# Four transposes first, then four centring products, in each dense quarter of a graph layer

**Profiler page.** How to read it: one execution, slowest core, us unless ns; L and a number is a source line. 1 busy time by engine, 2 the same in 40 slices (tenths; PEclk the granted TensorE clock), 3 DMA queues, 4 the chain that set the end, 5 groups by cost and what they waited for, 6 DMA issues and landing times.

```text
span 926.0 us, 20692 instructions
## 1 busy us (share of the span) xinstructions
PE 796.4 (86%) x5565; PEld 612.4 (66%) x5565; DVE 839.9 (91%) x2882; ACT 777.3 (84%) x3094; POOL 653.8 (71%) x694
## 2 busy tenths in 40 slices
PE   1399998998998989989899999989999999899930
PEld 1277777776676776777677676776777767667720
DVE  6647999999999999999889999999999999999770
ACT  0259999998999999999789999999999999898660
POOL 1777788777877878877876777778778777431432
PEclk9999999999999999998789999999999999997675
DMA  2912566575566574664755575664756756545232
GB/s 72 303 50 53 168 203 223 176 236 189 183 220 208 199 239 172 215 234 167 242 192 171 192 238 187 207 244 170 240 207 198 244 174 233 200 149 200 80 127 65
DMA packets 68804, 172.85 MB, mean 187 GB/s; under 512 B 14385, under 2 KB 34516, under 8 KB 62436
## 3 DMA queue, kind: packets, MB, share of 16 engines
q1 hardware_dynamic: 49870, 135.41, 43.2%
q0 software_dynamic: 18816, 36.08, 12.6%
HBM read 96.89 MB, written 77.04 MB: 188 GB/s over the span
## 4 chain that ended last, share of the span: by engine, by line
DVE 66%; PE 13%; issue 9%; DMA 5%; ACT 3%; DVEq 1%; SPq 1%; POOL 0%; POOLq 0%; ACTq 0%
DVE bst L792 18%; DVE xo L847 18%; DVE ybuf L855 8%; DVE cjk L764 6%; DMA xin<-in_x 5%; DVE agg L879 4%; DVE oe L839 4%; PE pt L1159 3%; PE pu L1173 3%; DVE ye L963 2%; PE pt L1164 2%; ACT junk L1016 2%; PE pe_m L1197 1%; PE pe_m L1198 1%; PE pe_m L1199 1%
## 5 line engine op out<-in xcount | busy, mean ns | idle before, releaser
L482 POOL DMA_INDIRECT out<-oe,sstage x196 | 219.6, 1120 | 60.5 <-issue 60.2
L1159 PE MATMUL pt<-ident,xin 128*128 128x128 f32 x784 | 257.3, 328 | 3.1 <-issue 3.1
L477 POOL DMA_INDIRECT xd<-in_x,stage x196 | 201.3, 1027 | 59.7 <-issue 59.1
L477 POOL DMA_INDIRECT xs<-in_x,stage x196 | 205.1, 1046 | 53.3 <-issue 53.3
L1016 ACT ACTIVATE junk<-ybuf 128x128 bf16<-128x128 f32 x784 | 233.3, 305 | 1.5 <-DVE ybuf L855 1.4
L847 DVE SCALAR_TENSOR_TENSOR xo<-ybuf,rd,xin 128x128 f32<-128x128 f32 x784 | 227.6, 343 | 0.0
L1173 PE MATMUL pu<-w,ct 128*128 128x128 f32 x1568 | 225.3, 294 | 0.0
L1173 PEld LDWEIGHTS pu<-w,ct 128*128 128x128 f32 x1568 | 197.3, 201 | 6.8
L1164 PE MATMUL pt<-mt,pickb 48*128 48x128 bf16 x784 | 180.9, 231 | 0.2 <-ACT mt L989 0.2
L1016 ACT ACTIVATION_READ_ACCUMULATOR junk<-ybuf 128x1 f32 x784 | 153.4, 196 | 0.0
L792 DVE BATCH_NORM_STATS2 bst<-xin 128x6 f32<-128x256 f32 x392 | 143.2, 417 | 4.0 <-DMA xin<-in_x 3.8
(11 more groups left out here) (146 smaller groups left out, 1185.7 us busy)
## 6 DMA issues: line engine op xcount, KB each, us to landing
xin<-in_x SPq DMA_DIRECT2D x96, 512.0 KB, 4.2
out<-xo SPq DMA_DIRECT2D x48, 1024.0 KB
srow<-src_rows SPq DMA_DIRECT2D x49, 256.0 KB
edge_rows<-oe SPq DMA_DIRECT2D x49, 256.0 KB
same<-same_segment SPq DMA_DIRECT2D x49, 128.0 KB, 5.9
xs<-in_x,stage POOLq DMA_INDIRECT x196
xd<-in_x,stage POOLq DMA_INDIRECT x196, 3.6
out<-oe,sstage POOLq DMA_INDIRECT x196
```

The lines of the kernel that those rows point to most:

```text
L477: pool.indirect_dma_start(out=to, out_offset=None, in_=rows, in_offset=bass.IndirectOffsetOnAxis(ap=index, axis=0), bounds_check=limit, oo ...
L482: pool.indirect_dma_start(out=out, out_offset=bass.IndirectOffsetOnAxis(ap=index, axis=0), in_=rows, in_offset=None, bounds_check=row_limi ...
L1159: pe.matmul(pt[:, q % 2, f], xin[:, s.buf(), col * D:(col + 1) * D], ident[:], is_transpose=True, start=True, stop=False)
```

**Timings so far.**

| | before |
|---|---|
| time of the profiled execution | 927.68 us |
| its span in the profile | 926.0 us |
| mean granted TensorE clock | 0.949 of full |
| busy: TensorE, its weight loads, VectorE, ScalarE, GpSimd | 796.4, 612.4, 839.9, 777.3, 653.8 us |
| transposes of the dense rows, L1159 | 784, 257.3 us, 328 ns each |
| centring products, L1164 | 784, 180.9 us, 231 ns each |
| chain that ended last | VectorE 66%, TensorE 13% (L1159 3%, L1164 2%), issue 9%, DMA 5% |

**Task.**

```python
h = relu(layernorm(x))                       # x: 100000 x 128, f32
msg = (h[src] @ W1 + (h[src] * h[dst]) @ W2) * norm[src] * norm[dst]     # 25000 edges
h_N = segment_sum(msg, dst) + h @ W1         # norm = deg ** -0.5
y = where(h_N >= 0, h_N, 0.2 * h_N)
out = x + y / max(sqrt(sum(y * y, axis=1)), 1e-12)
```

**Modification.** In each quarter the four transposes are issued first and the four centring products after them. The bank's first transpose alone has `start=True`, and the last product alone has `stop=True`. The wait for the means (`mt_evac`) stands after the four transposes of quarter 0, where it stood after the first.

```diff
                     for t in range(4):
-                        f = slice(t * D, (t + 1) * D)
                         col = q * 4 + t
-                        pe.matmul(pt[:, q % 2, f], xin[:, s.buf(), col * D:(col + 1) * D], ident[:],
-                                  is_transpose=True, start=True, stop=False)
-
-                        if q == 0 and t == 0:
-                            pe.wait_ge(mt_evac, s(1))
-                        last = pe.matmul(pt[:, q % 2, f], pickb[:, col:col + 1].to_broadcast([3 * TD, P]), mt[:], start=False, stop=True)
+                        pe.matmul(pt[:, q % 2, t * D:(t + 1) * D], xin[:, s.buf(), col * D:(col + 1) * D], ident[:],
+                                  is_transpose=True, start=t == 0, stop=False)
+                    if q == 0:
+                        pe.wait_ge(mt_evac, s(1))
+                    for t in range(4):
+                        col = q * 4 + t
+                        last = pe.matmul(pt[:, q % 2, t * D:(t + 1) * D], pickb[:, col:col + 1].to_broadcast([3 * TD, P]),
+                                         mt[:], start=False, stop=t == 3)
                     last.then_inc(t_done, 1)
```

**Outcome.** New time over old: 0.9797, so faster.

The kernel after takes 903.80 us, the median of 12 runs (900.38 to 907.03). In the same rounds the kernel before took 923.78 us (917.80 to 935.39, 12 runs). The ratio is 0.9797, with a 95% interval of 0.9771 to 0.9823: 2.0% faster, and the runs lie closer together. All ratios leave disturbed runs out, so that one can differ from the quotient of two medians. The profiled execution after took 903.47 us, with a span of 901.8 us.

A forecast was written before the change was run, and what follows sets the result against it. VectorE was taken to set the pace in ordinary stretches, TensorE only at the edges and in one slow-clock stretch. Savings of about 5, 3 and 2 us summed to minus 10 us, 917.5 us, between 904 and 936.

The forecast's parts named there:

- The direction and the places: Whole kernel: faster, by TensorE's saving at the edges and in a slow-clock stretch; faster by over 1% had chance 0.45.
- a change of kind costs: Dense quarters on TensorE: the change removes only changes of kind, no work; a quarter falls from 1.67 to roughly 1.1 us.
- most of TensorE's saving: Ordinary stretches: of over 110 us of TensorE's time in 49 steps, most turns into waiting, with VectorE busy 19.72 of 20 us.
- the sum of what lies on the path: First two steps, slow-clock stretch and last dense step together: minus 10 us, giving 917.5 us.
- the first two steps: Start of the run, where TensorE leads: eight quarters give back about 5 us.
- one stretch with a slow clock: Stretch at granted clock 0.75, TensorE full: VectorE's missing 2 us in 20, over some 50 us, give about 3 us.
- the last dense step: End of the run, where VectorE also runs dry: gives 2 us.
- 0.6 us: Each dense quarter on TensorE: estimated saving, 2.3 us a step, over 110 us of TensorE's time in 49 steps.
- The feared way: TensorE, idle more often, loses its full clock in more steps: about 945 us; slower by over 1% had chance 0.19.
- 945 us: Whole kernel, slower case: four more stretches like the one at 0.75, about 6 us of VectorE each, and no gain.
- the theory's reason for the cost: TensorE's weight loads: behind a change of kind the load is not drawn ahead of its matmul.

**Why the prediction named the right way and too small a size.**

**Main cause of the measured 2.0%.** In each dense quarter TensorE turns four blocks of x with f32 transposes and adds a small bf16 product to each. It loses about 0.14 us at each change from one kind to the other. Four transposes followed by four products change kind twice instead of eight times, so a quarter takes 0.86 us instead of 1.67 us at the full clock. That pays where TensorE sets the pace, at the start and at the end of the run. With the new order in the last three steps alone the kernel took 0.990 of the time before (0.9827 to 0.9971), and the end was as short as with the new order everywhere. For the start the times say less. With the old order in the first three steps alone the kernel took 0.989 (0.9814 to 0.9966) against 0.980 with the new order everywhere. But with the new order in the first three steps alone it took 0.997 (0.9915 to 1.0018): in its trace VectorE had the whole lead of 10.1 us in the second step and lost 7.3 us of it on the way, 3.3 us in one step in which TensorE's clock fell to 0.50.

**The direction and the places were right.** It was forecast that the gain is a little over 1%, that a change of kind costs (no instruction is removed), and that most of TensorE's saving, over 110 us, would end as waiting because VectorE is busy nearly all the time in the middle. TensorE's busy time fell by 118 us, and the time by 20. An order that leaves six changes of kind, with no product right behind the transpose of its own place, kept the 0.42 us of a pair and took 0.996 of the time before; so it is the kind, and not the place in PSUM, that costs.

**The term that failed: the sum of what lies on the path.** It was 5 us for the first two steps, 3 us for one stretch with a slow clock and 2 us for the last dense step, 917.5 us in all, with a lower bound of 904. Measured were 903.8 us. In the two profiles the parts are 10.1 us at the start, 5.1 us in the middle and 8.9 us at the end. Not all of the miss is in these terms: the sum started from 927.68 us, the median of three runs, where 12 runs gave 923.78, and those 3.9 us are chance.

- *A quarter saves more.* 0.6 us was estimated, by putting a product at 0.11 us as an upper bound and counting one change of kind, where two are left (to the products and back). Four products and the change back take 0.33 us together, so the saving is 0.81 us at the full clock. At the durations of the slow clock, at the start, a quarter fell from 2.50 us (44.21 to 46.71) to 1.58 us (44.23 to 45.81), which saves 0.92 us. Eight quarters give 6.5 to 7.4 us and not 5.
- *The clock at the start was left out.* The second step, at the full clock in both traces, became 3.2 us shorter from scan to scan (VectorE scans the edges once a step), which is four quarters of 0.81 us. The first scan came 7.0 us sooner. TensorE's durations were long from 44.2 to about 63.7 us before, and only to about 52 us after. Part of that was the execution and not the order: with the old order in the first three steps and the new one in the others, the durations became short at about 53 us, and the first scan came 4.4 us sooner than before and 2.5 us later than after. In that execution the durations were long again in the second step, and its second scan was 2.9 us ahead of before, where after was 10.1 us ahead. In three traces with the old order at the start the second scan stood at 76.9, 79.8 and 81.7 us, in three with the new one at 69.3 to 69.7, so the start is worth 7 to 12 us by the execution. How much of it the clock makes is not settled: 24 products ahead of the first step of the kernel before, to bring the clock up, left the time as it was (ratio 0.9996, 0.9939 to 1.0052). From 44 to 64 us the profile gives a granted clock of 1.00 in both kernels, so here the durations had to be read (0.62 us a pair, as at a clock of 0.53 later, against 0.42).
- *The end was counted by one idle gap.* The sum took 2 us for VectorE running dry. From the last but one scan to the last it took 18.9 us before and 11.3 us after, 7.6 of the 8.9 us. Four quarters of 0.81 us explain 3.2 us of that. The rest goes with the clock: before, it was 0.53 from 865.6 to 880.0 us, with TensorE full all that time, and VectorE was busy for 11.16 of the 18.9 us. After, it stood at 1.00, but the end is short without that too: with the new order in the last three steps alone the clock was 0.51 for 6.9 us of the last dense step, and the last two intervals took 26.7 us together, against 26.3 after and 34.2 before. Why the clock was down for longer in the kernel before is not shown. Six traces agree on the size: with the new order in the last steps the last interval was 11.3, 11.3, 11.3 and 11.6 us, with the old one 18.9 and 18.4 us.

**The feared way did happen, and cost nothing.** A slower kernel was to come from TensorE losing its full clock more often. In the two profiles the mean granted clock did fall, from 0.949 to 0.909, and in 12 runs of the kernel after it was 0.900 to 0.919. In the two profiles the fall goes with less busy time of TensorE (796.4 to 678.2 us); that the idle time is what lowers the clock is not shown, and stretches at 0.50 and 0.53 came with TensorE busy all the time (last section). But between 100 and 820 us VectorE was busy for 708 us of 720 at 0.92, against 705 at 0.98 before: a slower TensorE now fits into its own slack. The estimate had priced a fall of the clock with the old load of TensorE in mind. Its 945 us don't follow from its own terms either: four stretches of 6 us on top of 927.68 us are about 952.

**The loads of the stationary operand.** Among transposes a load starts 0.11 us ahead of its matmul (509.47 and 509.58 us, in the order with six changes). Behind a change between f32 transpose and bf16 product the load starts together with its matmul (both at 510.96 us). That was the theory's reason for the cost, and the cost goes with it: in the kernel before, a transpose whose load starts 0.09 us ahead, behind f16 products, has a pair of 0.36 us, and one whose load comes with its matmul a pair of 0.42 us. That the late load is the cause is read from this; no run moves it alone.

**What stays open.** How much of the gain lies in the middle is not settled. From the second to the last but one scan the kernel before took 783.6 us and the kernel after 778.5 us. The other traces suggest that it depends on the clock. With the old order in that stretch 779.7 us were seen at a mean clock of 0.98 between 100 and 820 us (new order only in the last three steps), and 790.9 us at 0.94 (new order only in the first three); before had 0.98. With the new order there it took 778.5 and 780.0 us (old order only in the first three steps), both at 0.92. So in these five traces the middle is worth 0 to 5 us where the clock of the old order stays up, and 11 to 12 us where it falls. With TensorE filled again in the middle by repeated transposes the kernel took 909.6 us, 5.8 us more than after, but the interval (0.9772 to 0.9895) also holds the 0.980 of after.

**What to carry to other kernels.**

Where TensorE goes back and forth between f32 transposes and small bf16 products, count the changes of kind (about 0.14 us each here) and group by kind as far as the kernel's buffers allow, here four of each; the price of a change is read from start to start, not from the busy time of an instruction (transposes of 0.27 us each start 0.11 us apart). An engine that is not the bottleneck on average can still set the pace while the pipeline fills and drains, as TensorE did here, where 10.1 and 8.9 of the 24.2 us between the two profiles lie in the first two and the last two steps: sum its saving over those steps, at the clock that holds there. Slack on such an engine also kept the falls of its clock from reaching the bottleneck here: with the new order the last two steps took 26.7 us from scan to scan with the clock at 0.51 for 6.9 us, and 26.3 us without such a fall in the last dense step.

**What the runs showed of the hardware that was not expected.**

The granted clock fell with TensorE busy. With the new order in the first three steps alone, eight pairs by turns without a gap (124.0 to 127.2 us) were followed by a stretch at 0.50; in the kernel before, eight pairs with one wait of 0.17 us (862.1 to 865.6 us) by a stretch at 0.53. With each quarter's transposes issued three times in a row, TensorE was busy for 672.65 of the 720 us from 100 to 820 and the granted clock was 1.00. With the old order it was busy for 666.71 us at 0.98, and for 682.62 us at 0.94 in the kernel with the new order in the first three steps alone: as full by the profile, yet at another clock.
